# Order of the first image's key transfers on SyncE's queue, and no matmuls of ones ahead of the first search slot

## The chip, the cores and the metric

The kernel runs on the eight cores of one Trainium2 chip. Every core works on two of the sixteen images and exchanges nothing with the others. The metric is the device time in microseconds (us) of the slowest core. TensorE (PE) multiplies, VectorE (DVE) and ScalarE (ACT) read what it leaves in PSUM, GpSimd (POOL) does small elementwise work, and SyncE (SP) issues nearly all DMA transfers.

## The reference

```
x = x + attention(group_norm(x))          # 8 heads of 12, 1024 tokens, softmax, projection
x = x + mixture(group_norm(x))            # 4 experts, top 2, 1x1 convolutions, relu
```

x is 16 images of 96 channels by 32 x 32 pixels, in float32. In the attention, q, k and v are projections of the normalised image; each head takes softmax(q k / sqrt(12)) over 1024 keys and multiplies by v. Only the start of the attention of a core's first image is touched here.

## The kernel before

**Units.** A unit of attention is one image b, one half of its queries (512) and one group g of four heads. Units 0 to 7 are (b, half, g) counted with g fastest: unit 0 is image 0, half 0, group 0; unit 1 is image 0, half 0, group 1. Queries and keys are each split in three bf16 parts. `Qs` and `Ks` hold them so that one matmul over 108 partitions sums nine products of parts; three more rows carry the query's maximum, subtracted inside the product.

**Slots.** The main loop on PE runs over slots 8 (`UNIT`) and up. In each slot PE does four search matmuls (`score_m`, L881), whose maxima DVE takes (L1464), and from slot 11 on also four score matmuls of the unit that is attended (`score_t`, L866), whose exponentials ACT takes (L1166), and the products with v (`prob_v`, L905). The search runs ahead of the attention: unit 1, that is group 1, is searched first, in slots 8 to 15, and unit 0, group 0, is attended from slot 11 on. Unit 0's own maxima were found before the loop, by float32 matmuls over 32 rows (`difference` L672, `score_half` L679).

**Ahead of the loop** PE runs those float32 matmuls, then eight selections of the query parts into place (`select_q`, L699), the first half of v (L723), the transpose of unit 0's maxima (`max_`, L741), and then `keep_warm(6, MXB)`: six bf16 matmuls of ones, 128 x 128 by 512 columns, into a bank that nobody reads (L649). Slot 8 follows: four searches, `project_later` (L713, the projection of the other half of the queries), `project_second(0)` (L734, a projection of the second image, which needs `xn[:, 1]` from ACT, L1153). Slots 9 and 10 hold four searches each, and three more of L734. Between slot 8 and slot 11 nothing else is on PE.

**What slot 8 waits for.** The first search waits on `k_in[0][1]` (all six transfers of group 1's keys), on the placed queries of group 1 (`q_placed`), and on its bank. Slot 11's first score waits on `mrow_in[0]` (the three rows of maxima that `place_max(0)` writes), on `k_in[0][0]` (group 0's keys) and on the placed queries of group 0.

**The keys' way.** Each group of the first image needs six transfers into `Ks`: four `send_k_high(g, j)` (one per head, 72 KB, from SBUF, L429), and two that `load_k_first(g)` issues (288 KB each, read back from DRAM, L445). Before those, `store_k_first(g)` writes the middle and low parts to DRAM in four transfers (48 KB each, L438); it waits for POOL's last split of the keys (L1633), and `load_k_first(g)` waits until the four stores of its own group have landed. SP carries all of them out in program order, and waits in that order too; `place_max(0)` (L473) stands behind them.

Of the kernel before, what the change touches and what calls it, by code (L numbers as in the profile page):

```python
# [28 lines left out]
HG = 4  # L29
# [36 lines left out]
SC, MXB, ACC, MISC = 0, 3, 6, 7  # L66
# [24 lines left out]
def steps_end(m):  # L91

    _, _, tiles, first = MAXIMA[m]
    return first + tiles * UNIT // QT
# [34 lines left out]
def acc_slot(hh):  # L129

    return LEAD + HSTEPS * (hh + 1)
# [106 lines left out]
def attention_mixture_kernel(nc, x, x_rest, wqk, wv, wp, gw, gb, w1, b1, w2, b2, b2_tiles, ident, gavg, spread_den,  # L238
                             one_row, expert_rows, out):
    with ExitStack() as ctx:  # L240
# [173 lines left out]
        def _(sp):  # L414
# [11 lines left out]
            def send_k_high(g, j):  # L426

                r = VW * j + D * g
                sp.dma_start(Ks[0:PARTS * D, 0, g, j], parts_all[r:r + D, 1, 0].unsqueeze(1).broadcast_to(  # L429
                    [D, PARTS, N])).then_inc(k_in[0][g], 16)  # L430

            def store_k_first(g):

                for done in (k_mid, k_parts):
                    sp.wait_ge(done, HALVES)
                for j in range(HG):
                    r = VW * j + D * g
                    sp.dma_start(k_first_dram[g, :, :, j].rearrange("p d n -> d p n"), parts_all[r:r + D, 1, 1:PARTS]).then_inc(  # L438
                        k_first_out[g], 16)

            def load_k_first(g):

                sp.wait_ge(k_first_out[g], 16 * HG)
                for k in range(1, PARTS):
                    sp.dma_start(Ks[k * PARTS * D:(k + 1) * PARTS * D, 0, g].rearrange("p h n -> p (h n)"),  # L445
                                 k_first_dram[g, k - 1].rearrange("d h n -> d (h n)").unsqueeze(1).broadcast_to(
                                     [D, PARTS, HG * N])).then_inc(k_in[0][g], 16)
# [19 lines left out]
            def place_max(m):  # L467

                u, tile, tiles, _ = MAXIMA[m]
                b, half, g = unit(u)  # L470
                for k in range(PARTS):
                    sp.wait_ge(mparts_ready, PARTS * m + k + 1)
                    sp.dma_start(Qs[PAIRS + k:PAIRS + k + 1, b, half, g, :, tile * P:(tile + tiles) * P],  # L473
                                 mparts[0:HG * tiles, k, :]).then_inc(mrow_in[m % 2], 16)
# [15 lines left out]
            def run_pass():  # L490

                sp.wait_ge(k_hi, HALVES)
                for j in range(HG):
                    send_k_high(1, j)
                for j in range(HG - 1):
                    send_k_high(0, j)
                for g in (1, 0):
                    store_k_first(g)
                load_k_first(1)
                load_k_first(0)  # L500
                send_k_high(0, HG - 1)
                place_max(0)
                todo = {}
                for m in range(1, len(MAXIMA)):
                    todo.setdefault(steps_end(m) + 0.5, []).append((place_max, m))
                for hh in range(OWN * HALVES - 1):
                    todo.setdefault(acc_slot(hh) + 0.6, []).append((collect_den, hh))
                    todo.setdefault(acc_slot(hh) + 3.6, []).append((spread_den_rows, hh))
                todo[UNIT + 1] = [(store_half, 1), (load_half, 1)]
                todo[2 * UNIT + 1] = [(store_image, 1)]  # L510
                todo[2 * UNIT + 2] = [(load_image_parts, 1)]
                todo[3 * UNIT] = [(store_image, 0)]
                todo[3 * UNIT + 1] = [(load_image_parts, 0)]
                for slot in sorted(todo):
                    for do, which in todo[slot]:
                        do(which)
# [38 lines left out]
            sp.dma_start(gb_sb[:], gb.partition_broadcast(P)).then_inc(w_in, 16)  # L555
            set_key_ones()
            run_pass()

            def store(b, i, cols, done):
# [14 lines left out]
            with sp.If(done == 0):  # L574
                store_last(stored)
                sp.wait_ge(stored, 16 * (HALVES + 1 + len(LAST_SHARES)))
                sp.dma_start(queue, x_rest).then_inc(queued, 16)
                for dst, src in WEIGHTS_MORE:
                    sp.dma_start(dst[:], src).then_inc(more_in, 16)
                sp.wait_ge(queued, 16)  # L580
                with sp.Fori(0, PASSES):

                    sp.wait_ge(arrived, len(go))
                    for s in pass_sems:
                        sp.sem_clear(s)
                    sp.sem_clear(arrived)
                    for s in go.values():
                        sp.sem_inc(s, 1)
                    for b in range(OWN):
                        load_image(b, queue)  # L590
                    run_pass()
                    for b in range(OWN):
                        for half in range(HALVES):
                            sp.wait_ge(x_in[b][half], 16)
                    sp.dma_start(queue_next, queue[OWN:OTHERS]).then_inc(shifted, 16)
                    sp.wait_ge(shifted, 16)
                    sp.dma_start(queue[0:OTHERS - OWN], queue_next).then_inc(shifted, 16)
                    sp.wait_ge(shifted, 32)
                for b in range(OWN):
                    sp.wait_ge(redone, REDO * (b + 1))  # L600
                    sp.dma_start(out[b], res[:, b]).then_inc(stored_again, 16)
                sp.wait_ge(stored_again, 16 * OWN)
# [6 lines left out]
        def _(pe):  # L609
            def run_pass(mixing):  # L610
# [35 lines left out]
                def keep_warm(n, bank):  # L646

                    for _ in range(n):
                        pe.matmul(ps[:, bank, :], warm[:, 0:P], warm[:, P:], start=True, stop=True)  # L649
# [32 lines left out]
                def select_q(n):  # L682

                    g, j = SELECT_ORDER[n]
                    if n == 0:
                        pe.wait_ge(select_set, PARTS)
                        for done in (q_hi, q_mid, q_parts):
                            pe.wait_ge(done, 1)
                    if g == 1 and j < HG - 1:
                        pe.wait_ge(raised_by, SHARED - HG + 2 + j)  # L690
                    elif g == 1:
                        pe.wait_ge(max_done, SHARED)
                    elif (1, j) in BY_ACT:
                        pe.wait_ge(put_act, BY_ACT.index((1, j)) + 1)
                    else:
                        pe.wait_ge(put_dve, BY_DVE.index((1, j)) + 1)
                    rows = slice(VW * j, VW * j + UNITS * D)
                    for k in range(PARTS):
                        mm = pe.matmul(ps[0:PAIRS, SELECT_BANKS[j], :], select[rows, g, k],  # L699
                                       parts_all[rows, 0, k, 0:HALF], start=k == 0, stop=k == PARTS - 1)  # L700
                    mm.then_inc(select_mm, 1)
# [230 lines left out]
                do_jobs(FIRST_MAX)  # L932
                for n in range(SELECT_AHEAD + 1, len(SELECT_ORDER)):
                    select_q(n)
                keep_warm(6, MXB)
                for slot in range(UNIT, SLOTS):
                    a = attended(slot)
                    if a == 0:
# [52 lines left out]

            pe.wait_ge(warm_set, 2)
            run_pass(True)
            pe.wait_ge(flags_ready, 1)
            done = pe.value_load(complete[0:1, 0:1], min_val=0, max_val=1)
            with pe.If(done == 0):
                with pe.Fori(0, PASSES):
                    pe.drain().then_inc(arrived, 1)
                    pe.wait_ge(go["pe"], 1)
                    pe.sem_clear(go["pe"])  # L1000
                    run_pass(False)
# [735 lines left out]
```

## Time and profile before

| what | value |
| --- | --- |
| time, median of 3 runs | 261.45 us (261.36 to 261.5) |
| span of the profiled execution, slowest core (core 2) | 261.0 us |
| spans of the eight cores | 255.6 to 261.0 us |
| PE busy on core 2 | 250.1 us, 96% |
| DVE, ACT, POOL busy on core 2 | 192.3, 167.7, 50.6 us |
| DMA moved | 11.69 MB, mean 45 GB/s |

A span runs from the first to the last instruction of a core. The profiled execution has no time of its own beside its span; the median of the runs is 0.45 us above the span. Matmuls are pipelined, so PE counts as busy while it is not at its peak; the granted clock tells at which rate its columns pass (1.00 is 2.4 GHz, 0.50 is 1.2 GHz). "Idle before" is the time for which an engine stood still ahead of a piece, with what ended it.

### The profile page before, as it was taken

Reading aid. Unit: us, or ns where it says so; the run is one execution under the profiler, and the core shown is the slowest. Engines: PE = TensorE matmul, PEld = TensorE weight load, DVE = VectorE, ACT = ScalarE, POOL = GpSimd, SP = SyncE. Lnnn points to the kernel's source line nnn. Section 1 sums busy time; section 2 is a strip of 40 time slices with the busy share of each in tenths; the row PEclk is TensorE's granted clock in tenths of the full one; section 3 lists DMA queues with packets and bytes.
Section 4 is the critical chain, followed back from the end, with each engine's and each line's share of the span. In section 5 each row is a group of like instructions: output and inputs, shape, how many; then the busy total and the mean of one; then the engine's idle time right before and its main releaser. Section 6 shows DMA issues by size and latency. Waiting matters only on the chain.

```text
span 261.0 us, 3856 instructions; the slowest of 8 cores (255.6 to 261.0 us)
## 1 busy us (share of the span) xinstructions
PE 250.1 (96%) x1338; PEld 93.7 (36%) x1338; DVE 192.3 (74%) x413; ACT 167.7 (64%) x340; POOL 50.6 (19%) x66
## 2 busy tenths in 40 slices
PE   6689999999999999999999999999999999999992
PEld 2255533232434333232333323233232533246551
DVE  4628848988977899879999987899895244536762
ACT  2568735867777786667778766677877766802520
POOL 6252028916800200400020040002001200000300
PEclk9968959999999999999999999999999999999999
DMA  6454600411571251100000010000001000000202
GB/s 137 101 74 81 181 3 6 127 50 45 148 209 54 66 161 57 43 4 0 0 2 5 3 41 3 0 0 4 5 0 43 4 0 0 3 0 0 62 1 69
DMA packets 8253, 11.69 MB, mean 45 GB/s; under 512 B 3660, under 2 KB 5388, under 8 KB 7868
## 3 DMA queue, kind: packets, MB, share of 16 engines
q1 hardware_dynamic: 7760, 11.26, 16.6%
q10 hardware_dynamic: 468, 0.12, 0.4%
q8 instruction: 12, 0.20, 0.3%
q14 instruction: 13, 0.11, 0.1%
HBM read 7.84 MB, written 2.70 MB: 40 GB/s over the span
## 4 chain that ended last, share of the span: by engine, by line
PE 88%; DVE 5%; SPq 2%; DMA 2%; issue 1%
PE ps L905 22%; PE ps L881 20%; PE ps L866 20%; PE ps L815 4%; PE ps L672 4%; DVE hm L1464 3%; PE ps L781 2%; DMA gb_sb<-in_gb 2%; PE ps L979 2%; SPq L554 2%; PE ps L649 2%; PE ps L723 2%; PE ps L748 2%; PE ps L792 2%; PE ps L699 2%; PE ps L774 1%
## 5 line engine op out<-in xcount | busy, mean ns | idle before, releaser
L1166 ACT ACTIVATE probs<-ps 128x512 f32<-128x512 f32 x256 | 131.6, 607 | 43.5 <-PE ps L866 43.5
L1464 DVE TENSOR_REDUCE hm<-ps 128x1 f32<-128x512 f32 x224 | 137.6, 682 | 22.7 <-PE ps L881 22.3
L866 PE MATMUL ps<-Qs,Ks 111*128 111x512 bf16 x256 | 91.8, 380 | 0.0
L881 PE MATMUL ps<-Ks,Qs 108*128 108x512 bf16 x224 | 85.0, 386 | 0.9 <-DVE X L1307 0.6
L905 PE MATMUL ps<-probs,V 128*32 128x512 f32 x512 | 62.0, 599 | 0.0
L881 PEld LDWEIGHTS ps<-Ks,Qs 108*128 108x128 bf16 x224 | 22.1, 98 | 55.3 <-DVE hm L1464 33.9
L866 PEld LDWEIGHTS ps<-Qs,Ks 111*128 111x128 bf16 x256 | 25.0, 98 | 31.1 <-ACT probs L1166 11.6
L1582 POOL TENSOR_TENSOR mparts<-mts,ones 16x128 bf16<-16x128 f32 x16 | 6.3, 391 | 138.2 <-ACT mts L1068 137.6
L905 PEld LDWEIGHTS ps<-probs,V 128*32 128x32 f32 x512 | 13.1, 109 | 29.5 <-issue 15.2
L1298 DVE CUSTOM_DVE_ANT_0 probs<-ps,probs 128x512 f32<-128x512 f32 x16 | 10.2, 688 | 5.0 <-PE ps L679 5.0
L672 PE MATMUL ps<-Qs 32*128 32x512 f32 x32 | 13.0, 844 | 0.1
L679 PE MATMUL ps<-Qs 32*128 32x512 f32 x32 | 12.2, 780 | 0.0
L649 PE MATMUL ps<-warm 128*128 128x512 bf16 x28 | 10.0, 498 | 1.6 <-DVE eps L1525 1.6
L1333 DVE TENSOR_SCALAR parts_all<-ps,b_sb 128x512 f32<-128x512 f32 x6 | 4.5, 751 | 9.2 <-PE ps L781 9.2
L1113 ACT ACTIVATE probs<-ps 128x512 f32<-128x512 f32 x16 | 9.0, 596 | 1.6 <-PE ps L672 1.3
L1659 POOL TENSOR_TENSOR res<-res,X 96x512 f32<-96x512 f32 x2 | 2.5, 1258 | 37.2 <-DVE res L1393 37.2
L672 PEld LDWEIGHTS ps<-Qs 32*128 32x128 f32 x32 | 5.8, 239 | 5.5 <-ACT probs L1113 5.2
L1582 POOL TENSOR_TENSOR parts_all<-qkf,ones 96x1024 bf16<-96x1024 f32 x4 | 7.6, 1890 | 0.2
L1256 DVE BATCH_NORM_STATS2 stats<-X 96x6 f32<-96x512 f32 x8 | 5.3, 682 | 2.1 <-DMA X<-in_x 2.1
L781 PE MATMUL ps<-xn,w_sb 96*128 96x512 f32 x12 | 6.7, 636 | 0.0
L679 PEld LDWEIGHTS ps<-Qs 32*128 32x128 f32 x32 | 6.0, 230 | 0.8 <-issue 0.5
L723 PE MATMUL ps<-wv_sb,xn 96*128 96x96 f32 x32 | 4.4, 281 | 1.8 <-DMA gb_sb<-in_gb 1.8
(133 smaller groups left out, 187.6 us busy)
## 6 DMA issues: line engine op xcount, KB each, us to landing
Qs<-q_scratch SPq DMA_DIRECT2D x18, 144.0 KB
Ks<-k_scratch SPq DMA_DIRECT2D x6, 288.0 KB
Ks<-k_first_scratch SPq DMA_DIRECT2D x4, 288.0 KB
q_scratch<-parts_all SPq DMA_DIRECT2D x3, 288.0 KB, 8.7
X<-in_x SPq DMA_DIRECT2D x4, 192.0 KB, 4.5
den<-r_scratch SPq DMA_DIRECT2D x3, 256.0 KB
Ks<-parts_all SPq DMA_DIRECT2D x8, 72.0 KB
k_scratch<-parts_all SPq DMA_DIRECT2D x3, 192.0 KB, 2.4
```

The lines of the kernel that those rows point to most:

```text
L649: pe.matmul(ps[:, bank, :], warm[:, 0:P], warm[:, P:], start=True, stop=True)
L672: pe.matmul(ps[:, DIFFER_BANKS[n % len(DIFFER_BANKS)], :], q0[VW * j:VW * (j + 1), qt * P:(qt + 1) * P], kd[VW * j:VW * (j + 1), :], start ...
L679: pe.matmul(ps[:, HALF_BANKS[n % RING], :], q0[VW * j:VW * (j + 1), qt * P:(qt + 1) * P], k0[VW * j:VW * (j + 1), :], start=True, stop=Tru ...
L781: pe.matmul(ps[:, MISC, :], w1_sb[:, blk * P:(blk + 1) * P], xn[:, 0, half * HALF:(half + 1) * HALF], start=True, stop=True).then_inc(misc ...
L815: mm = pe.matmul(ps[0:C, Y_BANKS[n // BLK + last], cols], w2_sb[:, blk, :], hdn[b][:, blk, half * HALF + cols.start:half * HALF + cols.sto ...
L866: mm = pe.matmul(ps[:, bank, n * queries:(n + 1) * queries], Ks[0:ROWS, b, g, j, kt * P:(kt + 1) * P], Qs[0:ROWS, b, half, g, j, tile * P: ...
L881: pe.matmul(ps[:, bank_of("search", m), :], Qs[0:PAIRS, b, half, g, h, qt * P:(qt + 1) * P], Ks[0:PAIRS, b, g, h, kh * HALF:(kh + 1) * HAL ...
L905: mm = pe.matmul(ps[VW * j:VW * (j + 1), ACC, tile * P:tile * P + queries], V[b][:, kt, HG * g + j, :], probs[:, a % PROB_BUFS, j, n * que ...
L1166: nc.scalar.activation(probs[:, a % PROB_BUFS, j, :], ps[:, SCORE_BANKS[HG * a + j], :], ACT.Exp, scale=SCALE).then_inc(exp_done, 1)
L1298: nc.vector.tensor_tensor_reduce(out=tile_, in0=ps[:, HALF_BANKS[n % RING], :], in1=tile_, scale=1.0, scalar=LEAST, op0=ALU.add, op1=ALU.m ...
L1464: nc.vector.tensor_reduce(hm[u % 2][:, h, qt, kh:kh + 1], ps[:, bank_of("search", n), :], AX.X, ALU.max).then_inc(max_done, 1)
L1582: nc.gpsimd.tensor_tensor(dst[i], src, one, ALU.mult).then_inc(done[0], 1)
```

## The change

The order of the transfers on SP's queue was: four high parts of group 1, three of group 0, the stores of group 1, the stores of group 0, the loads of group 1, the loads of group 0, the last high part of group 0, `place_max(0)`. It becomes: four high parts of group 1, two of group 0, the stores of group 1, the other two high parts of group 0, the loads of group 1, the stores of group 0, the loads of group 0, `place_max(0)`. The transfers themselves, their count and their sizes stay. On PE the six matmuls of ones ahead of slot 8 are left out; those at the start of the kernel, in front of the last products and in its tail stay.

```
@@ run_pass of SyncE
                 for j in range(HG):
                     send_k_high(1, j)
-                for j in range(HG - 1):
+                for j in range(HG // 2):
                     send_k_high(0, j)
-                for g in (1, 0):
-                    store_k_first(g)
+                store_k_first(1)
+                for j in range(HG // 2, HG):
+                    send_k_high(0, j)
                 load_k_first(1)
+                store_k_first(0)
                 load_k_first(0)
-                send_k_high(0, HG - 1)
                 place_max(0)
@@ run_pass of TensorE
                 for n in range(SELECT_AHEAD + 1, len(SELECT_ORDER)):
                     select_q(n)
-                keep_warm(6, MXB)
                 for slot in range(UNIT, SLOTS):
```

## Rows read from the trace of the kernel before

**Rows 1.** The page, core 2: span, granted clock in 40 slices, chain that ended last

```profile
span 261.0 us, 3856 instructions; the slowest of 8 cores (255.6 to 261.0 us)
...
PEclk9968959999999999999999999999999999999999
...
PE 88%; DVE 5%; SPq 2%; DMA 2%; issue 1%
```

**Rows 2.** Spans and mean granted clock of the cores, four of eight

```profile
core 2: 261.0 us, clock 0.973
core 3: 258.5 us, clock 0.995
core 4: 260.3 us, clock 0.986
core 5: 255.6 us, clock 0.998
```

**Rows 3.** PE's timeline, core 2: start, duration, line, names, shapes, count

```profile
33.59 2.74 PE L649 MATMUL ps<-warm 128*128 128x512 bf16 x6
36.12 1.91 PE L881 MATMUL ps<-Ks,Qs 108*128 108x512 bf16 x4
...
44.35 0.38 PE L881 MATMUL ps<-Ks,Qs 108*128 108x512 bf16 x1
```

**Rows 4.** PE's timeline, core 5, the same three places

```profile
30.93 1.47 PE L649 MATMUL ps<-warm 128*128 128x512 bf16 x6
32.23 1.03 PE L881 MATMUL ps<-Ks,Qs 108*128 108x512 bf16 x4
...
39.13 0.38 PE L881 MATMUL ps<-Ks,Qs 108*128 108x512 bf16 x1
```

**Rows 5.** PE's timeline, core 3, the same three places

```profile
33.61 1.47 PE L649 MATMUL ps<-warm 128*128 128x512 bf16 x6
34.92 1.03 PE L881 MATMUL ps<-Ks,Qs 108*128 108x512 bf16 x4
...
41.81 0.38 PE L881 MATMUL ps<-Ks,Qs 108*128 108x512 bf16 x1
```

**Rows 6.** Windows of core 2: stretch, length, granted clock, DMA share, GB/s

```profile
26.00:27.00 1.00, 1.00 0.68 254
...
31.00:32.00 1.00, 1.00 0.68 156
32.00:33.00 1.00, 0.50 0.17 33
...
38.00:39.00 1.00, 0.59 0.00 0
```

**Rows 7.** PE's windows and lines, core 2, as the clock last rose before

```profile
20.00:21.00 1.00, 1.00 (x8) 0.50 0.01 4
21.00:22.00 1.00, 1.00 (x8) 0.62 0.46 70
...
L679 PE MATMUL ps<-Qs 32*128 32x512 f32 x10 | 4.8, 1061 | 0.0
L672 PE MATMUL ps<-Qs 32*128 32x512 f32 x9 | 4.7, 1062 | 0.0
```

**Rows 8.** SP's queue on core 2: start, time to issue, line, count

```profile
20.37 3.22 SPq L438 DMA_DIRECT2D k_first_scratch<-parts_all  x8
23.73 3.89 SPq L445 DMA_DIRECT2D Ks<-k_first_scratch  x4
27.66 0.79 SPq L429 DMA_DIRECT2D Ks<-parts_all  x1
32.99 2.14 SPq L473 DMA_DIRECT2D Qs<-mparts  x3
```

**Rows 9.** SP's queue on core 3, the loads of both groups

```profile
28.27 3.24 SPq L445 DMA_DIRECT2D Ks<-k_first_scratch  x4
```

**Rows 10.** Timelines of DVE and ACT on core 2, what stands ahead of slot 8

```profile
31.39 0.69 DVE L1418 CAST Qs<-ps 108x512 bf16<-108x512 f32 x1 [0.57 <-PE ps L699]
...
36.86 2.48 DVE L1464 TENSOR_REDUCE hm<-ps 128x1 f32<-128x512 f32 x4 [3.88 <-PE ps L881]
...
34.17 1.24 ACT L1153 ACTIVATE xn<-X,bi,sc 96x1024 f32<-96x1024 f32 x1
```

More of the change, by code:

```diff
@@ L494, in run_pass @@
                     send_k_high(1, j)
-                for j in range(HG - 1):
+                for j in range(HG // 2):
                     send_k_high(0, j)
-                for g in (1, 0):
-                    store_k_first(g)
+                store_k_first(1)
+                for j in range(HG // 2, HG):
+                    send_k_high(0, j)
                 load_k_first(1)
+                store_k_first(0)
                 load_k_first(0)
-                send_k_high(0, HG - 1)
                 place_max(0)
@@ L934, in run_pass @@
                     select_q(n)
-                keep_warm(6, MXB)
                 for slot in range(UNIT, SLOTS):
```

## The prediction

> **What bounds the kernel now.** I began with the page. Its chain of what ended last is 88% PE [rows 1], so an edit ahead of the main loop pays if it moves the time at which PE enters the dense part of the loop. The slices of the granted clock dip in the third and fourth slice and again in the sixth, 32.6 to 39.2 us; the second dip is where the change acts.
>
> Next came the spans of the cores, since the slowest one is the metric: core 2 at 261.0, core 4 at 260.3 [rows 2]. I then followed PE's own timeline from the first matmul of ones to the first search of slot 11, on three cores. Call the first moment W, the second S.
> - Core 2: W 33.59, first search 36.12, S 44.35 [rows 3].
> - Core 5: W 30.93, first search 32.23, S 39.13 [rows 4].
> - Core 3: W 33.61, first search 34.92, S 41.81 [rows 5].
>
> Behind S the cores agree, whatever happened before: 261.0 - 44.35 = 216.65, 255.6 - 39.13 = 216.47, 258.5 - 41.81 = 216.69 [rows 2 to 5]. So a core ends at S + 216.6, and the question is only what S becomes. From the first search to S, cores 5 and 3 take 6.90 and 6.89. I read these 6.9 us as plain PE work at the full clock, with no wait in it, because two cores whose W lies 2.7 us apart need the same. Core 2 takes 8.23 for the same work.
>
> The windows of core 2 say why: its clock is 1.00 up to 32, 0.50 from there, and 0.59 on average in 38 to 39 [rows 6]. With two levels only, 0.59 puts the rise at 38 + 0.82 = 38.82. The sum checks. Between W and 38.82 PE did 5.23 us at half rate, which is 2.62 us of full-rate work. The full-rate work from W to S is 1.30 (ones, core 5) + 6.90 = 8.20. So S should be 33.59 + 8.20 + 2.62 = 44.41, and it is 44.35.
>
> **The change part by part.**
>
> *The six matmuls of ones.* At the full clock they take 32.23 - 30.93 = 1.30 us (core 3: 1.31) [rows 4, 5]. On core 2, at half rate, 36.12 - 33.59 = 2.53 us [rows 3]. They write a bank nobody reads, but they stand in program order ahead of slot 8, so they are on the path unless slot 8 has to wait for something else. Three things could take their place.
> - The placed queries and the banks: DVE's last placing starts at 31.39 and takes 0.69, thus ends 1.5 us ahead of W, and DVE then stands idle 3.88 us until the first search arrives [rows 10]. No wait from there.
> - The keys of group 1: the two parts of the change meet here, next paragraph.
> - `xn[:, 1]`, for the first L734: ACT ends it at 35.41 [rows 10], 1.82 behind W. L734 stands behind four searches and L713, at half rate some 3.4 us of work (each block is 0.86 at full rate: one eighth of the 6.90), so it comes at 37.0. On a core with the full clock it would come 1.7 behind W and wait about 0.1; those cores are not the slowest.
>
> *The keys of group 1.* On core 2 their stores begin at 20.37, when POOL has split the last part; the load pieces start at 23.73 [rows 8]. The new order puts between them two high parts of 0.79 each where four stores of 3.22 / 8 = 0.40 stood: 20.37 + 1.61 + 1.58 = 23.56. So the first load is issued 0.17 earlier. Its two pieces hold 576 KB, and the transfers ran at 156 to 254 GB/s [rows 6], so 2.3 to 3.7 us; even with 2 us in hand for start and landing, my estimate, they are in by 29.3 to 31, in both orders ahead of W at 33.59. On core 2 the new order thus costs and brings 0. On core 3 the loads go out at 28.27 over 3.24 us [rows 9], and the same reckoning gives 32.6 to 34 for group 1 against W 33.61: there the old order might have made the earlier search wait 0 to 0.4, and the new one takes some 1.5 us off it (eight stores no longer ahead, but four, and one high part fewer). Core 3 ends 2.5 us ahead of core 2, so I take 0 for the time.
>
> *The keys of group 0.* This is what the new order makes late. Their stores are issued behind group 1's loads, at about 23.56 + 3.89 / 2 = 25.5 to 27.1, their packets queue behind 576 KB, and SP waits for them before it issues the loads. Bound from below: no wait, loads out by 29, landed by 33. From above: the stores land 3.7 + 2 us behind 27.1, at 32.8, loads out at 34.8, landed at 40. I take 35, nearer to the lower end, since all key transfers together ended before 33 in the old order [rows 6] with the same bytes. They are needed at S, and the new S is 43: hidden at either end, by 3 us at the worst. `place_max(0)` is queued behind that wait on SP. It starts at 32.99 today [rows 8]; if the wait lasts to the upper end it starts at 34.8 and is through at 37, plus its landing, against 43. Nothing else sits behind it on SP until the second half of the queries, which follows slot 8. The Trainium skill, page "DMA: Bandwidth & Descriptors", section "Queues, rings and completion order", says that each DMA engine takes one queue's descriptors in ring order. That is the rule that speaks against the order of the new stores, and by it the upper end would hold; the sum stays the same, as 40 is below 43.
>
> *The clock.* Without the ones, what does the 5.23 us at half rate look like? If the rise stays at 38.82, the core still loses 2.62 us to it, and the work that is gone is 1.30 at full rate: S = 33.59 + 6.90 + 2.62 = 43.11 by the same sum that gave 44.41. The saving is 1.30, not 2.53, since the search and projection matmuls that move up are then run at half rate in place of the ones. Will the rise stay? Engine PE is without a gap from W in both cases. What changes is which matmuls fill the time before 38.82: float32 ones over 96 rows get a larger share, up to all of the last 3.5 us. The trace has a harder case: core 2's clock rose near 21.8 (0.62 in 21 to 22) while PE ran nothing but float32 matmuls over 32 rows, L672 and L679, at 0.50 [rows 7]. Projections over 96 rows should do as well. The Trainium skill, page "TensorE: Matmul & The Clock Gate", says the default is throttled and activity releases it; the rows agree, and by that rule too any dense matmuls serve, so that ones are not special.
>
> Sum: 261.0 - 1.30 = 259.7 of span, and with the 0.45 between span and median, **260.15 us**. The next core, 4, goes from 260.3 to 259.0 and does not take over.
>
> **The rivals.**
> - *The low stretch ends with the work, not with the clock on the wall.* Then the ones leave at the price they had on core 2, 2.53: 261.45 - 2.53 = 258.9. For it: on core 2 the rise did come behind just this string of work. Against it: cores 3 and 5 ran the same string with no low stretch at all, so it is not the work alone that sets it.
> - *The rise comes late.* If searches and projections do not bring the clock back as early as the ones did, it stays at 0.50 past 38.82. Each us of delay costs 0.5. At 41.4 the saving of 1.30 is used up; 3 us late it gives 261.45 + 0.2 = 261.65, not to be told from no change. Rows 7 speak against it.
> - *The rise never comes before S: the case on the other side.* The whole 6.90 runs at half rate, S = 33.59 + 13.80 = 47.39, 3.04 later: 264.5. It becomes slower by more than 0.2% once the rise is past 42.5. Same mechanism further on, with all 3.04 from core 2's slot 8 to 11.
> - *The ones were only filling a wait.* If slot 8 is held by group 1's keys up to 36, the change brings 0: 261.45. It would need them 5 us later than reckoned.
>
> **How the numbers follow.** Forecast 62%. Low stretch moves with the work 13%. Rise late, within 0.2% in the end: 11%. Wait in place of the ones 7%. No rise before S 7%. What a measurement here tells from no change is about 0.2%, 0.52 us. So faster 62 + 13 = 75%, same 18%, slower 7%. The forecast's own range is 259.6 to 260.8: the spread of the known runs, 0.14, and 0.5 for W and the moment of rise, which differ from core to core. With the faster rival and the hidden case in it, 258.8 to 261.5 leaves out 18%.
>
> **What would show it.** Right: on the slowest core L881 follows L699 with no L649 between; the first L881 at half rate near 33.6; granted clock back at 1.00 near 38.8; L881 of slot 11 near 43.1; 216.6 from there to the end; SP issues group 1's two loads near 23.6, group 0's between 27 and 33. Wrong: an idle of PE ahead of the first L881 with a DMA as its releaser (keys), idle ahead of the first L866 (group 0's keys or the maxima), or 0.50 in the windows past 40.

## The result and the profile after

Over twelve runs of each, the changed kernel has a median of 260.52 us (259.84 to 261.29) and the kernel before 261.88 (261.36 to 264.64). The ratio is 0.9958, 95% interval 0.9939 to 0.9977: faster by 0.42%, about 1.1 us. Forecast were 1.30 us and 260.15. In some executions the cores of one die or both run at a lower clock and take longer; those are left out of all ratios and means below, while the medians hold every execution.

The page of the profiled execution, slowest core (answers to [rows 1]), and the spans of four cores (to [rows 2]):

```profile
span 259.0 us, 3844 instructions; the slowest of 8 cores (256.6 to 259.0 us)
...
PEclk9799979999999999999999999999999999999798
...
PE 89%; DVE 6%; DMA 2%; issue 1%; ACT 1%; ACTq 0%; DVEq 0%
```

```profile
core 0: 258.8 us, clock 0.971
core 1: 259.0 us, clock 0.977
core 2: 258.1 us, clock 0.982
...
core 5: 256.6 us, clock 0.983
```

The profiled execution took 260.96 us, 1.96 above its slowest span; over all runs the time lies 1.7 to 2.0 us above the slowest span, 1.8 on average. So the profiled execution of before, with its span of 261.0, was not the 261.45 us I set it against, but a slower one; 261.0 + 1.8 puts it near 262.8, an estimate.

PE's timeline of core 1, the slowest (to [rows 3]):

```profile
32.31 1.89 PE L882 MATMUL ps<-Ks,Qs 108*128 108x512 bf16 x4
33.99 1.89 PE L714 MATMUL ps<-xn,wqk_sb 96*96 96x512 f32 x2
35.70 1.04 PE L735 MATMUL ps<-xn,wqk_sb 96*96 96x512 f32 x2
...
40.89 0.38 PE L882 MATMUL ps<-Ks,Qs 108*128 108x512 bf16 x1
```

The first search comes right behind the selections, and no DMA releases it. The windows of PE on that core (length, PE busy and count, granted clock, DMA share, GB/s; to [rows 6]):

```profile
31.00:32.00 1.00, 1.00 (x5) 1.00 0.07 20
32.00:33.00 1.00, 1.00 (x4) 0.66 0.00 0
33.00:34.00 1.00, 1.00 (x4) 0.50 0.00 0
34.00:35.00 1.00, 1.00 (x3) 0.50 0.78 180
35.00:36.00 1.00, 1.00 (x3) 0.64 0.79 248
36.00:37.00 1.00, 1.00 (x4) 1.00 0.68 169
```

The clock falls at 32.3, where the first search starts, and is back at 35.7, worked out as in the prediction from the means of 0.66 and 0.64. SP's queue on that core (to [rows 8]):

```profile
20.54 1.75 SPq L438 DMA_DIRECT2D k_first_scratch<-parts_all  x4
22.34 2.25 SPq L429 DMA_DIRECT2D Ks<-parts_all  x2
25.32 1.56 SPq L445 DMA_DIRECT2D Ks<-k_first_scratch  x2
26.98 1.92 SPq L438 DMA_DIRECT2D k_first_scratch<-parts_all  x4
32.47 1.57 SPq L445 DMA_DIRECT2D Ks<-k_first_scratch  x2
34.09 1.80 SPq L473 DMA_DIRECT2D Qs<-mparts  x3
```

Group 0's loads wait 3.6 us for their stores (issued by 28.9, next issue 32.47), and `place_max(0)` waits behind them. The windows show their bytes on the wire from 34 to 37, against a need at 40.9.

**One measure for every kernel.** The start of v's matmuls (L723 before, L724 after) stands ahead of everything that was changed on PE, and S, the first search of slot 11, behind it. On core 5 of before v starts here:

```profile
27.35 1.13 PE L723 MATMUL ps<-wv_sb,xn 96*128 96x96 f32 x8
```

So its v to S is 39.13 - 27.35 = 11.78 [rows 4]. Read so on all cores of a profile, the values fall into three classes: no low clock between v and S, a short low stretch of 3.4 us (as core 1 above), a long one of 6.8 us (as core 2 of before, 32.0 to 38.8 [rows 6]).

| kernels (profiles x cores) | none | short | long | mean |
| --- | --- | --- | --- | --- |
| six ones (before, new order with ones: 16) | 11.78 x4 | 13.42 to 13.46 x5 | 14.94 to 15.10 x7 | 13.71 |
| no ones (changed kernel twice, old order once: 24) | 10.70 x1 | 12.12 to 12.18 x12 | 13.69 to 14.38 x11 | 12.87 |

Inside a class the ones cost about what was forecast: 1.08, 1.29 and 1.2 us. But the shares of the classes differ: 4 of 16 cores had no low stretch with ones, 1 of 24 has none without, and the mean gain from v to S is 0.84, not 1.2. These counts are small. They do not show by themselves that the ones keep a core out of a low stretch, as the kernels with twelve ones and with float32 ones, below, have no such core among 16.

### The profile page after: what moved, and what is told of

Its sections match the earlier page's. It is cut to its first block, busy times and chain, and to the rows that moved or that the text cites. A ratio compares the mean times of both kernels' runs of the same rounds, so it can differ in the third digit from the quotient of the medians.

```text
span 259.0 us, 3844 instructions; the slowest of 8 cores (256.6 to 259.0 us)
## 1 busy us (share of the span) xinstructions
PE 248.8 (96%) x1332; PEld 91.8 (35%) x1332; DVE 192.3 (74%) x413; ACT 167.2 (65%) x340; POOL 50.5 (20%) x66
## 4 chain that ended last, share of the span: by engine, by line
PE 89%; DVE 6%; DMA 2%; issue 1%; ACT 1%; ACTq 0%; DVEq 0%
PE ps L906 22%; PE ps L882 20%; PE ps L867 20%; PE ps L816 4%; PE ps L673 4%; DVE hm L1464 3%; PE ps L979 3%; PE ps L782 2%; DMA place<-in_ident 2%; PE ps L650 2%; PE ps L749 2%; PE ps L793 2%; PE ps L775 1%; PE ps L735 1%; PE ps L700 1%; PE ps L724 1%
## 5 line engine op out<-in xcount | busy, mean ns | idle before, releaser
L867 PEld LDWEIGHTS ps<-Qs,Ks 111*128 111x128 bf16 x256 | 24.9, 98 | 31.2 <-ACT probs L1166 11.6
L680 PE MATMUL ps<-Qs 32*128 32x512 f32 x32 | 11.5, 633 | 0.0
L673 PE MATMUL ps<-Qs 32*128 32x512 f32 x32 | 11.3, 639 | 0.2 <-ACT probs L1113 0.2
L650 PE MATMUL ps<-warm 128*128 128x512 bf16 x22 | 8.5, 531 | 1.6 <-DVE eps L1525 1.6
L979 PE MATMUL ps<-xn,w_sb 96*128 96x512 f32 x12 | 7.1, 755 | 0.0
L782 PE MATMUL ps<-xn,w_sb 96*128 96x512 f32 x12 | 6.7, 636 | 0.0
L673 PEld LDWEIGHTS ps<-Qs 32*128 32x128 f32 x32 | 4.4, 182 | 6.3 <-ACT probs L1113 5.9
L816 PE MATMUL ps<-probs,w_sb 128*96 128x256 f32 (+1 forms) x18 | 6.0, 462 | 0.0
```

The source lines that it names most:

```text
L673: pe.matmul(ps[:, DIFFER_BANKS[n % len(DIFFER_BANKS)], :], q0[VW * j:VW * (j + 1), qt * P:(qt + 1) * P], kd[VW * j:VW * (j + 1), :], start ...
L680: pe.matmul(ps[:, HALF_BANKS[n % RING], :], q0[VW * j:VW * (j + 1), qt * P:(qt + 1) * P], k0[VW * j:VW * (j + 1), :], start=True, stop=Tru ...
L782: pe.matmul(ps[:, MISC, :], w1_sb[:, blk * P:(blk + 1) * P], xn[:, 0, half * HALF:(half + 1) * HALF], start=True, stop=True).then_inc(misc ...
L816: mm = pe.matmul(ps[0:C, Y_BANKS[n // BLK + last], cols], w2_sb[:, blk, :], hdn[b][:, blk, half * HALF + cols.start:half * HALF + cols.sto ...
L867: mm = pe.matmul(ps[:, bank, n * queries:(n + 1) * queries], Ks[0:ROWS, b, g, j, kt * P:(kt + 1) * P], Qs[0:ROWS, b, half, g, j, tile * P: ...
L979: pe.matmul(ps[:, SC + i % ROT, :], w1_sb[:, blk * P:(blk + 1) * P], xn[:, 1, half * HALF:(half + 1) * HALF], start=True, stop=True).then_ ...
```

## The experiments

Kernels of one group ran on one chip, against the same runs of before. "Mean core" is the span averaged over cores and over the runs that the ratio uses. The edit of a run stands ahead of its expectation. "Theory" and "rival" are the two outcomes named ahead of each run.

### The two halves of the change

> The changed kernel once more, so that the others are compared with it on one chip. Forecast as recorded: 1.3 us below before, ratio 0.995; the first result was 0.9958 (0.9939 to 0.9977). If the gain were luck of the draw, the ratio would come out within 0.998 to 1.002 here.

Measured: 0.9964 (0.9940 to 0.9988). Mean core 257.50 against 258.00 of before, slowest core on average 258.59 against 259.62. The gain is there again: 1.0 us on the slowest core, only 0.5 on the average one. The mean granted clock is 0.985, against 0.989 of before.

```
-                keep_warm(6, MXB)
```

> Only the six matmuls of ones are left out; SyncE's order is the old one. My theory (the whole gain is the ones, the keys wait for nobody): same as the changed kernel, ratio to before 0.995, and in the profile no DMA as releaser ahead of the first search. Rival (the keys of group 1 bind once the ones are gone): on cores whose loads go out late, as core 3 of before (28.27), the first search waits up to 1 us for a DMA, and the ratio lies nearer 0.998.

Measured: 0.9963 (0.9941 to 0.9985), the changed kernel's ratio. So the whole measurable gain is the ones. The mean core is at 257.34. But the rival has a point in one place. In its profile, core 7 issued the loads latest, and the first search did wait; that core was the slowest of the eight (259.9):

```profile
27.16 3.18 SPq L445 DMA_DIRECT2D Ks<-k_first_scratch  x4
```

```profile
33.61 1.89 PE L881 MATMUL ps<-Ks,Qs 108*128 108x512 bf16 x4 [0.64 <-DMA Ks<-k_first_scratch]
```

With the ones out and the old order, the keys of group 1 bind by 0.6 us on a core whose queue runs late, and on four of its eight cores the first search's weight load waits for them, 0.4 to 1.1 us. In the two profiles of the changed kernel PE itself has no such idle; on two of sixteen cores the weight load waits for the keys, 0.4 and 0.8 us, behind the selections' matmuls. So the new order does bring these keys earlier: from the start of POOL's last split (L1632 or L1633) to the first load it is 7.0 us on average in the two profiles of the changed kernel, 7.7 in the two with the old order. The times do not tell the two kernels apart.

The SyncE half of the change's diff, as it stands ahead of the prediction; the six matmuls of ones stay:

```
                     select_q(n)
                 keep_warm(6, MXB)
                 for slot in range(UNIT, SLOTS):
```

> Only SyncE's order is new; the six matmuls of ones stay. My theory: ratio 1.000 within 0.002; from the first matmul of ones to the first search of slot 11 8.2 us at full clock, about 10.8 with a low stretch, as before. Rival (the order carries part of the gain): ratio 0.997 or less. Group 0's two loads are issued near 30 and nobody waits for them.

Measured: 263.6 us, 1.0058 (1.0012 to 1.0103). My 1.000 within 0.002 missed. The profile taken shows nothing new: v to S is 11.77, 13.46 or 14.95, no wait for keys, last loads of group 0 hidden. The mean core is 258.3, 0.3 above before with an uncertainty of 0.25; what is slower is the slowest core, which in four of the seven runs behind the ratio had a granted clock of 0.958 to 0.965, as no core had in the 26 of before. None of those runs was profiled, so where that core lost its clock stays open. It is at least no sign that the new order brings time.

```
-                keep_warm(6, MXB)
+                keep_warm(12, MXB)
```

> Twelve matmuls of ones instead of six, old order. My theory (the low stretch ends at its own time, so ones cost their full-rate time, 1.30 us for six): 1.3 us above before, ratio 1.005; the low stretches are as long as before, 3 to 7 us. Rival 1 (ones cost what they take at half rate): 2.5 us above before, ratio 1.010. Rival 2 (more ones end the low stretch earlier, so they pay for themselves): ratio below 1.003 and the clock back at 1.00 sooner after it fell.

Measured: 1.0051 (1.0020 to 1.0083), 262.78 us: 1.3 us slower, as the theory had it. Mean core +1.57. v to S is 14.71 to 14.76 on six cores and 16.2 to 16.35 on two: 13.46 + 1.30 = 14.76 for the short class. The low stretches last 3.4 us on those six cores and 6.8 on the two, as with six ones. Ones cost their full-rate time; a second six does not buy a shorter low stretch, and no core of this profile is without one. Both rivals are out.

### What the fall of the clock hangs on

```
-                keep_warm(6, MXB)
+                pe.wait_ge(set_up, 3)
+                for _ in range(6):
+                    pe.matmul(ps[:, MXB, 0:P], ones[:], ones[:], start=True, stop=True)
```

> The changed kernel with six float32 matmuls of ones (128 x 128 by 128 columns, the same 1.3 us at full clock) where the bf16 ones stood. The profiles so far: without ones nearly every core has a low stretch around the first searches and the mean clock is 0.985; with six bf16 ones some cores have none and the mean is 0.989. Theory A (any dense matmul does as well, the low stretch is a matter of the moment alone): ratio to before 1.000, mean clock as before, 0.988 to 0.989. Theory B (float32 matmuls bring the clock back less well than bf16 ones, which is why search and projection in their place lose half the gain): mean clock 0.983 to 0.985, ratio 1.003 or more.

Measured: 1.0019 (0.9986 to 1.0052), mean clock 0.9872 against 0.9877 of before in the same group. Nearer to theory A. In the profile v to S is 13.52 to 13.56 on four cores and 15.05 to 15.15 on four, close to the values of before, and no core is without a low stretch. Float32 matmuls in the place of the bf16 ones give back before's time and mean clock, so the kind of matmul is not what costs the changed kernel part of its gain.

```
                     if n >= 2:
                         score_half(n - 2)
+                    if n >= 6 and n < SHARED and n % 2 == 0:
+                        keep_warm(1, MISC)
```

> The changed kernel with one bf16 matmul of ones behind every second pair of the float32 matmuls over 32 rows (five in all), where PE waits for ACT. Theory: the clock falls around the first searches because of thin work before them; five ones there keep it up on some cores, so the time from the end of the selections to the first search of slot 11 is nearer 6.9 than 9 us, ratio to before 0.993. Rival: they lengthen the stretch that ACT and DVE pace, W comes up to 1 us later, ratio 0.997 or more.

Measured: 1.0025 (0.9987 to 1.0062). The theory's 0.993 missed and the rival's 0.997 or more holds, but what both named is there. v to S is 10.70 on four cores of eight, against one of 24, and v itself starts at 29.3 to 32.6, on average 31.2, 3 us later than the 28.0 of the changed kernel. The float32 pairs had no room for them; my 1 us for that was too small.

```
                 for n in range(SELECT_AHEAD + 1, len(SELECT_ORDER)):
+                    keep_warm(1, MXB)
                     select_q(n)
```

> The changed kernel with one bf16 matmul of ones ahead of each of the last two selections, where PE waits for DVE's and ACT's placing. Theory: two ones inside an existing gap cost at most 0.2 us and prevent the fall on a few more cores: ratio to before 0.994 to 0.996. Rival: no effect on the clock, ratio 0.9965 as the changed kernel, or up to 0.4 us worse.

Measured: 259.15 us, 0.9882 (0.9847 to 0.9917): better than my best number, and about 3 us below before. All eight cores have the same v to S, 11.33, and the granted clock is 1.00 from 26 to 46 us on each.

```
-                store_k_first(1)
+                store_k_first(0)
                 for j in range(HG // 2, HG):
                     send_k_high(0, j)
+                load_k_first(0)
+                store_k_first(1)
                 load_k_first(1)
-                store_k_first(0)
-                load_k_first(0)
```

> The changed kernel with the stores and loads of group 0 ahead of those of group 1, so that the keys needed first come last. Group 1's loads are then issued near 30 to 32 and land 3 to 5 us later. If the keys can bind at all, the first search waits for a DMA until 34 to 36 on every core: 2 to 4 us slower than the changed kernel, ratio to before 1.004 to 1.012. If not, 0.9965.

Measured: 1.0208 (1.0161 to 1.0254), 5.5 us slower, more than expected. PE on core 2:

```profile
29.19 2.21 PE L700 MATMUL ps<-parts_all,select 24*108 24x512 bf16 x6
37.67 1.89 PE L882 MATMUL ps<-Ks,Qs 108*128 108x512 bf16 x4 [6.28 <-DMA Ks<-k_first_scratch]
```

The wait is 3.2 to 6.3 us by core, and the clock, low during it, is back only between 38.8 and 44.2. So group 1's keys are in time by order alone, and the group that comes second is 3 to 6 us late for slot 8 while it is early for slot 11.

### How little is enough, and where

> The kernel with one bf16 matmul of ones ahead of each of the last two selections once more, beside the three variants below. Theory (the two ones keep the clock at 1.00 through the first searches on every core): ratio to before 0.988 to 0.991, no granted clock of 0.50 between 28 and 42 us on any core, first search to first search of slot 11 7.1 us. Rival (the first result was a lucky draw of moments): 0.995, low stretches on several cores.

Measured: 0.9894 (0.9848 to 0.9940), 259.2 us. v to S 11.33 on all eight cores again, with no low clock between 24 and 46 us on any. The rival is out.

> Before with the six ones taken out and one put ahead of each of the last two selections; SyncE's order is the old one. Theory (keys of group 1 are in time in both orders): same as fill_selections_again within 0.002. Rival (at full clock the first search comes early enough to meet the keys): on cores whose loads go out past 27 the first search waits up to 1 us for a DMA, ratio 0.001 to 0.004 higher.

Measured: 0.9925 (0.9884 to 0.9966), 259.62 us; mean core 256.03, against 256.07 with the new order. v to S 11.33 on all eight. On three cores the first search's weight load waited 0.4 us for the keys, behind the selections' matmuls, and PE itself lost nothing. The ratio is 0.003 higher: outside the theory's 0.002 and inside the rival's range, but also inside both intervals, and the mean cores are equal. The order is not shown to matter here either; the margin it has is thin.

```
                 for n in range(SELECT_AHEAD + 1, len(SELECT_ORDER)):
                     select_q(n)
+                keep_warm(2, MXB)
```

> The changed kernel with two bf16 matmuls of ones behind the last selection, directly ahead of slot 8: as many as in fill_selections, in the other place. Theory (what counts is that the thin stretch of selections holds denser work, so the place decides): most cores keep a low stretch, mean clock 0.986 to 0.988, ratio 0.996 to 0.998. Rival (the number decides): as fill_selections, 0.988 to 0.991 and mean clock 0.994.

Measured: 0.9996 (0.9967 to 1.0024), mean clock 0.9868. The theory's clock came true; its ratio of 0.996 to 0.998 missed, and the rival is out. v to S: 10.9 on two cores, 12.6 on four, 14.15 on two. The mean core is 257.62, against 258.15 of before and 256.07 with the two inside. Same two matmuls, other place, and the slowest core gains nothing. On core 1 the clock falls among them, at 32.2:

```profile
31.99 0.88 PE L650 MATMUL ps<-warm 128*128 128x512 bf16 x2
32.67 1.91 PE L882 MATMUL ps<-Ks,Qs 108*128 108x512 bf16 x4
```

```profile
31.00:32.00 1.00, 1.00 (x6) 1.00 0.00 0
32.00:33.00 1.00, 1.00 (x4) 0.60 0.43 98
```

```
                 for n in range(SELECT_AHEAD + 1, len(SELECT_ORDER)):
+                    if n == SELECT_AHEAD + 1:
+                        keep_warm(1, MXB)
                     select_q(n)
```

> The changed kernel with one bf16 matmul of ones, ahead of the last but one selection alone. Theory (each filler raises the chance that the clock stays up): between the changed kernel and fill_selections, ratio 0.990 to 0.995, mean clock 0.988 to 0.993. Rival (one is enough): 0.987 to 0.989, since 0.2 us of ones is saved.

Measured: 258.77 us, 0.9874 (0.9824 to 0.9924), mean core 255.52 against 258.15 of before. The theory's 0.990 to 0.995 missed and the rival was right: one is enough; the intervals do not tell it from the kernel with two. On all eight cores v to S is 10.71 to 10.72. Core 4, PE's timeline, with the selections, the first search and S; then windows of all engines (clock third from the end):

```profile
28.99 1.13 PE L724 MATMUL ps<-wv_sb,xn 96*128 96x96 f32 x8
30.05 0.87 PE L700 MATMUL ps<-parts_all,select 24*108 24x512 bf16 x9
30.90 0.27 PE L742 MATMUL ps<-identity,negm 128*16 128x128 f32 x1
31.32 1.32 PE L700 MATMUL ps<-parts_all,select 24*108 24x512 bf16 x6
32.57 1.04 PE L882 MATMUL ps<-Ks,Qs 108*128 108x512 bf16 x4
...
39.71 0.38 PE L882 MATMUL ps<-Ks,Qs 108*128 108x512 bf16 x1
```

```profile
28.00:32.00 4.00, 3.85 (x30) 2.18 (x27) 3.35 (x11) 2.84 (x8) 0.00 (x0) 1.00 0.24 68
32.00:36.00 4.00, 4.00 (x15) 1.39 (x13) 3.23 (x8) 3.34 (x7) 2.46 (x5) 1.00 0.59 151
36.00:40.00 4.00, 4.00 (x14) 1.63 (x13) 3.90 (x7) 1.44 (x4) 3.77 (x5) 1.00 0.00 0
```

The record of the one matmul of ones itself is missing on this core; six others have it. From v to the first search it takes 3.58, the same as the cores of the changed kernel whose clock held until then: this matmul costs nothing, as it fills a time in which PE waited for DVE's and ACT's placing. And as it moves nothing behind it, it is not by a shift of the searches in time that it works. The second filler, ahead of the last selection, costs 11.33 - 10.71 = 0.62, where I had given both together at most 0.2.

**Where the clock falls.** In the nine profiles of kernels without a filler among the selections, leaving out the one with group 0's keys first, 61 cores of 72 have a low stretch around the first searches. Every one of these falls comes 2.5 to 4.0 us behind the start of v, whatever stands behind the selections: searches, two, six or twelve bf16 ones, float32 ones. The selections end about 3.6 us behind it, so half of these falls come before anything behind them could act. The filler that worked starts 2.0 us behind v.

## Why the prediction was right, and where not

**The ones leave at their full-rate price: right inside a class, wrong as the whole account.** The sum said 44.41 to 43.11. The same step, read on cores of the same class, measures 1.08, 1.29 and 1.2 us, and doubling the ones costs 1.3. The rivals that priced them at 2.53 or at 0 are out. So are the two in which the clock comes back later: the stretches around the first searches last 3.4 or 6.8 us with ones and without.

**"Rows 7 speak against it", projections and searches do as well as ones: this step held for the rise and left out the rest.** I took the low stretch as given and asked only about its end. Over the whole kernel the changed one has more low clock than before: a mean granted clock of 0.9849 against 0.9886. On a span of 258 us that is some 0.95 us of lost work, an estimate from these two means, and it goes most of the way from the 1.3 us of the ones to the 0.5 us that the mean core gains. The profiles place it in two parts. From v to S the mean gain is 0.84, with 1 of 24 cores free of a low stretch instead of 4 of 16. In the tail, four of the 24 cores lose 1.5 us more, 0.25 on average (next point). Which of the two the ones behind the selections bring about is open. With twelve ones or float32 ones all 16 cores have a low stretch around the first searches, and the falls come at the same place in every kernel, half of them ahead of the ones; so that the ones keep the clock up is not shown. That some cores have no low stretch stood in the rows I used: I took cores 3 and 5 for the full-rate length and against one rival, and not as a share that can change. That float32 matmuls do as well as bf16 ones, which [rows 7] suggested, holds by the kernel with float32 ones. The Trainium skill, page "TensorE: Matmul & The Clock Gate", Part 1, has it that the default state is throttled and activity releases the throttle; that agrees with every rise seen here. What decided this case is the fall, and that hangs on the thin selections ahead of the searches: one matmul of ones in them, and 32 of 32 cores in four profiles had none. Why one is enough is not shown, nor whether another matmul in that place would do.

**A core ends at S + 216.6: held on 20 of 24 cores without ones.** On the other four it is 217.8 to 218.1, because the clock is low once more in the tail. The slowest core of the profile is one of them: 259.0 - 40.89 = 218.1, where the prediction had named 216.6 as a sign of being right. Core 1 of the changed kernel, windows of PE:

```profile
238.00:240.00 2.00, 2.00 (x11) 1.00 0.00 0
240.00:242.00 2.00, 2.00 (x4) 0.63 0.61 184
242.00:244.00 2.00, 2.00 (x4) 0.52 0.03 12
244.00:246.00 2.00, 2.00 (x7) 1.00 0.01 4
```

That costs 1.5 us, and in this profile it made cores 0 and 1 the slowest. None of the 32 cores of the four profiles with six or twelve ones ahead of slot 8 had it, nor any of the 16 with two ones behind the selections or with fillers among the float32 pairs; but 8 of 32 in the four profiles with one or two fillers, and 2 of 8 with group 0's keys first. It was not foreseen, and its link to the start was not tried.

**The moments named as signs.** Forecast for the slowest core were the first search near 33.6, the clock back near 38.8 and S near 43.1; on core 1 they are 32.31, 35.7 and 40.89. The sum was written for core 2 of before, with v late and a long low stretch; the slowest core after has a short one, and is the slowest by its tail.

**The keys of group 1 cost and bring 0: right for the median**, as the same ratio with the old order shows. The limit was closer than reckoned: 0.6 us of wait on a core with loads at 27.16 in the old order. For core 3 the prediction had 0 to 0.4 with loads at 28.27. Three details of that reckoning were off, without a cost here. It has the new order put one high part fewer ahead of group 1's loads; it is one more, eight instead of seven. It has the first load 3.2 us behind the first store; on the sixteen cores it is 3.3 to 5.0, as SP also waits for the stores to land. And by the reckoning used for core 3, core 2's keys are in at 27.9 to 29.4, not 29.3 to 31; the 2 us for start and landing in it stood on no row.

**The keys of group 0: right on the slowest core, with less in hand elsewhere.** Issued 29.6 to 32.7 by core in the two profiles of the changed kernel, inside 27 to 33, and hidden; `place_max(0)` at 34.09 on core 1, below the 34.8 given as the worst. I had set both against an S of 43. On core 5 of the second profile of the changed kernel, whose clock stays up, S is 38.18, and the weights of the first score wait for the maxima, whose transfers now run behind group 0's keys (2.4 to 4.1 us from issue to landing by core, median of the three, in the two profiles of the changed kernel, against 1.7 to 3.2 in the two with the old order and no filler):

```profile
38.18 0.10 PEld L867 LDWEIGHTS ps<-Qs,Ks 111*128 111x128 bf16 x1 [0.33 <-DMA Qs<-mparts]
```

PE itself does not stop for it, but nothing is left to spare there. On core 1 the DMA engines stay busy until about 31 (share 0.57 in 30 to 31, 0.07 in 31 to 32), and the wait of 3.6 us ends at 32.47. The Trainium skill's rule on ring order (page "DMA: Bandwidth & Descriptors", section "Queues, rings and completion order"), by which the upper end was to hold, fits that: the stores are done only after group 1's bytes have passed. The landing, near 37, was two us later than the 35 I took.

**The wait for `xn[:, 1]` at full clock: small, but twice as large.** I said about 0.1; first search to S is 7.13 on every core with a full clock and without ones, against 6.90, so 0.23. It shows in the class without a low stretch, 1.08 instead of 1.30. Core 5 of the second profile of the changed kernel, the three pieces around it:

```profile
31.64 1.24 ACT L1153 ACTIVATE xn<-X,bi,sc 96x1024 f32<-96x1024 f32 x1
31.93 1.02 PE L714 MATMUL ps<-xn,wqk_sb 96*96 96x512 f32 x2
...
32.93 1.10 PE L735 MATMUL ps<-xn,wqk_sb 96*96 96x512 f32 x2
```

L735 comes 1.00 behind L714 instead of 0.86, and behind ACT's end at 32.88.

**The reference point.** I set the span of 261.0 against the median of 261.45 and took 0.45 for the offset; it is 1.8, so the profiled core 2 stood for an execution slower than the median one. The forecast of 260.15 in effect subtracts 1.30 from a median of three runs; over twelve runs that median is 261.88.

The time fell inside the range, in part by luck. 1.30 us was assumed on every core; it is 0.5 for the average core and 1.0 for the slowest, which is what the metric sees. My reading, not shown by a run, is that the slowest of eight nearly always has a low stretch with ones and without, so that it gets nearly the price inside a class.

## What to carry to other kernels

Before pricing a change on one core, read the same stretch on all eight: whether the clock falls there at all is a second quantity beside when it comes back, and an edit can move it, as the filler did. Matmuls of ones belong inside the thin stretch where PE waits anyway, not behind it: with the six behind the selections taken out and one of 0.2 us put among them the mean core is 2.6 us below before, with the six only taken out 0.5. When such padding leaves, look for the transfer it was hiding; with the old order it then stood 0.6 us in the path of one core.

## What the runs showed of the hardware

In a stretch where PE counts as busy nearly all the time (1.00 in every window from 28 to 32 us on core 1 of the changed kernel), one single bf16 matmul of ones decides whether the clock falls: it fell on 23 of 24 cores without it, on none of 8 with one, on none of 24 with two. Two right behind that stretch left 6 of 8 fallen.
